# Three weight chunks loaded ahead of all else, x and the norm weights behind the second slab, layer norm and the first key projection moved in the order of work

## What was changed

The list of loads now begins with chunks 0, 11 and 4; x and the two norm-weight vectors, which came first and third, come behind the slab load called ('slab', 1). On VectorE the key weight (two tiny operations) and the three stages of the first layer norm move from ticks 1, 3, 5 and 13 to ticks 97 to 107, and its inverse root on GpSimd moves with them. On TensorE the first key-projection matmul moves from tick 26, behind the third of the first chunk's eight groups of mask products, to tick 34, behind the sixth. The other ticks up to about 107 are renumbered. The diff also brings in code for loading a chunk in halves and for chain additions by DMA; with FIRST = -1 and ADD_BY_DMA = () neither does anything. What is left of it is the form of the waits in the chain: most steps now wait for each of their producers by itself, all on the one semaphore `chained`, where they waited once before.

```diff
@@ -141,24 +141,30 @@
 SCALE_ON_ACT = [1, 4, 8, 10, 11, 14, 15]
 NORM_PARTS = 4
 NF_RING, MASK_RING, COUNT_RING, CHAIN_RING, CODE_BANKS = 5, 4, 4, 4, 3
+ADD_FROM = 0
+FIRST = -1
+HALF_PASSES = 3
+ADD_BY_DMA = ()
 TERM_STEP = [0, 1, 2, 4, 5, 8, 9]
-LOADS = [('small', 0), ('chunk', 0), ('x', 0), ('chunk', 11), ('chunk', 4), ('ctx', 0), ('first_slab', 0), ('chunk', 1),
-         ('first_slab', 1), ('chunk', 6), ('first_slab', 2), ('first_slab', 3), ('chunk', 5), ('slab', 1),
+LOADS = [('chunk', 0), ('chunk', 11), ('chunk', 4), ('ctx', 0), ('first_slab', 0), ('chunk', 1), ('first_slab', 1),
+         ('chunk', 6), ('first_slab', 2), ('first_slab', 3), ('chunk', 5), ('slab', 1), ('x', 0), ('small', 0),
          ('mask', 0), ('slab', 2), ('slab', 3), ('chunk', 3), ('slab', 4), ('chunk', 14), ('chunk', 16),
          ('slab', 5), ('chunk', 13), ('slab', 6), ('chunk', 15), ('chunk', 12), ('slab', 7), ('chunk', 8),
          ('slab', 8), ('chunk', 2), ('chunk', 9), ('slab', 9), ('slab', 10), ('slab', 11), ('slab', 12),
          ('chunk', 10), ('chunk', 7), ('slab', 13), ('slab', 14), ('slab', 15), ('slab', 16), ('slab', 17),
          ('slab', 18), ('slab', 19)]
 AT = {
-    "absmax": [2, 38, 304, 119, 22, 70, 62, 436, 238, 310, 412, 9, 208, 176, 145, 204, 156],
+    "absmax": [1, 32, 304, 119, 17, 65, 57, 436, 238, 310, 412, 5, 208, 176, 145, 204, 156],
...
-    "key_weight": [1],
-    "layer_norm": [[3, 5, 13], [687, 691, 708]],
+    "key_weight": [106],
+    "layer_norm": [[97, 98, 107], [687, 691, 708]],
...
-    "project_kv": [[26, 41, 52, 56], [82, 85, 90, 94], [106, 113, 117, 120], [134, 140, 143, 147]],
+    "project_kv": [[34, 42, 47, 51], [77, 80, 85, 89], [104, 113, 117, 120], [134, 140, 143, 147]],
...
-    "root_x": [7, 694],
+    "root_x": [103, 694],
...
+        def by_dma(k, step):
+            return step in ADD_BY_DMA and k >= ADD_FROM
+
+        def wait_chained(eng, k, step):
+
+            if by_dma(k, step):
+                eng.wait_ge(added[step], 16 * (k - ADD_FROM + 1))
+            else:
+                eng.wait_ge(chained, 1 + rank("chain", k, step))
...
                 if step == 0:
-                    wait(dve, chained, first - 1)
+                    after(k - 1, 13)
                     ins = term_of(0, side["pos"])
                 elif step == 1:
+                    after(k - 1, 11)
                     ins = term_of(1, term[:, 0, 0:cols])
                 elif step == 2:
-                    wait(dve, chained, first - 1)
+                    after(k - 1, 12 if by_dma(k - 1, 13) else 13)
                     ins = term_of(2, side["neg"])
                 elif step == 3:
-                    dve.wait_ge(chained, first + 2)
+                    after(k, 0, 1)
...
                 elif step == 6:
-                    dve.wait_ge(chained, first + 5)
+                    after(k, 2, 4)
                     ins = dve.scalar_tensor_tensor(side["neg"], side["neg"], -1.0, term[:, 1, 0:cols], op0=ALU.add, op1=ALU.add)
                 elif step == 7:
-                    dve.wait_ge(chained, first + 6)
+                    after(k, 3, 5)
                     ins = dve.tensor_tensor(side["pos"], side["pos"], term[:, 0, 0:cols], ALU.add)
...
                 elif step == 13:
-                    dve.wait_ge(chained, first + 13)
+                    after(k, 11, 12)
...
```

More of the change, by code:

```diff
@@ L152 @@
 AT = {
-    "absmax": [2, 38, 304, 119, 22, 70, 62, 436, 238, 310, 412, 9, 208, 176, 145, 204, 156],
+    "absmax": [1, 32, 304, 119, 17, 65, 57, 436, 238, 310, 412, 5, 208, 176, 145, 204, 156],
     "add_attention": [684],
-    "add_eps_k": [87, 114],
+    "add_by_dma": [],
+    "add_eps_k": [82, 114],
     "add_eps_q": [196, 231, 261, 366, 419, 479, 525, 603],
-    "add_mask": [[14, 19, 23, 32, 35, 39, 46, 50], [63, 64, 67, 73, 80, 98, 101, 105], [124, 126, 152, 157, 160, 165, 182, 186],
+    "add_half": [],
+    "add_mask": [[9, 14, 18, 26, 29, 33, 40, 45], [58, 59, 62, 68, 75, 93, 96, 102], [124, 126, 152, 157, 160, 165, 182, 186],
         [214, 216, 223, 228, 248, 253, 260, 270], [297, 299, 301, 305, 323, 355, 357, 363], [409, 415, 417, 427,
@@ L160 @@
         [681, 685, 690, 697, 702, 706, 707, 713]],
-    "chain": [[88, 93, 99, 104, 109, 112, 115, 123, 132, 137, 180, 184, 245, 251, 257], [263, 268, 271, 283, 291, 296, 298,
+    "chain": [[83, 88, 94, 101, 109, 112, 115, 123, 132, 137, 180, 184, 245, 251, 257], [263, 268, 271, 283, 291, 296, 298,
         331, 341, 344, 348, 353, 359, 367, 380], [384, 386, 394, 399, 402, 405, 406, 443, 449, 458, 462, 466,
@@ L171 @@
     "copy_v": [127, 163],
-    "count_chain": [[58, 61, 68, 72, 92, 96, 103], [234, 239, 242, 246, 269, 275, 278], [302, 306, 350, 354, 392, 396, 400], [456,
+    "count_chain": [[53, 56, 63, 67, 87, 91, 100], [234, 239, 242, 246, 269, 275, 278], [302, 306, 350, 354, 392, 396, 400], [456,
         460, 467, 476, 505, 509, 512], [528, 531, 547, 550, 584, 588, 601], [609, 618, 629, 632, 677, 682, 688],
         [712, 717, 733, 736, 740, 746, 749], [752, 755, 764, 767, 786, 789, 792]],
[L175 to L178, removed]
+    "count_half": [],
+    "count_mask": [[6, 8, 10, 16, 19, 23, 28], [31, 35, 39, 46, 48, 79, 81], [95, 130, 142, 144, 148, 153, 158], [167, 171, 175,
+        178, 181, 199, 203], [259, 284, 288, 308, 315, 322, 328], [332, 335, 338, 342, 368, 374, 382], [429,
+        434, 440, 446, 485, 494, 501], [539, 560, 563, 566, 569, 623, 639], [644, 648, 653, 657, 662, 665, 673]],
     "down": [[791, 794, 800], [802, 805, 808], [810, 812, 814], [816, 822, 823]],
@@ L194 @@
         None, None, [693, 701, 705, 709]],
-    "norm_dve": [8, 49, 319, 141, 33, 83, 79, 451, None, 325, 428, None, 229, 191, 162, None, 170],
-    "norm_k": [102, 128],
+    "norm_dve": [4, 44, 319, 141, 27, 78, 74, 451, None, 325, 428, None, 229, 191, 162, None, 170],
+    "norm_half": [],
+    "norm_k": [99, 128],
     "norm_p": [241, 307, 356, 416, 475, 535, 586, 642],
     "one_over_sum": [237, 303, 352, 410, 469, 533, 582, 640],
+    "pair_half": [],
     "project": [[279, 282, 286, 290], [333, 336, 339, 343], [390, 393, 398, 401], [452, 454, 457, 459], [513, 516, 521, 524],
@@ L205 @@
-    "root_k": [89, 116],
+    "rmax": [3, 41, 313, 135, 24, 73, 69, 448, 249, 318, 424, 13, 224, 189, 154, 222, 166],
+    "root_k": [84, 116],
     "root_q": [198, 233, 264, 369, 423, 481, 527, 606],
-    "root_x": [7, 694],
-    "safe": [4, 43, 309, 131, 27, 75, 69, 442, 244, 314, 420, 16, 217, 183, 150, 218, 161],
+    "root_x": [103, 694],
+    "safe": [2, 37, 309, 131, 21, 70, 64, 442, 244, 314, 420, 11, 217, 183, 150, 218, 161],
     "scale_act": [None, [111, 121], None, None, None, None, None, None, [720, 724]],
-    "scale_dve": [[57, 59], None, [200, 202], [274, 276], [373, 376], [482, 484], [605, 608], [664, 667]],
+    "scale_dve": [[52, 54], None, [200, 202], [274, 276], [373, 376], [482, 484], [605, 608], [664, 667]],
@@ L310, in build @@
         slab_in = [sem(f"slab_in{i}") for i in range(SLAB_RING)]
+        half_in, half_amax, half_safe, half_rmax, half_normed, half_counted, half_masked = (
+            sem(n) for n in ("half_in", "half_amax", "half_safe", "half_rmax", "half_normed", "half_counted", "half_masked"))
         ctx_in, x_in, mask_in, small_in, y_out = (sem(n) for n in ("ctx_in", "x_in", "mask_in", "small_in", "y_out"))
@@ L319, in build @@
         chain_counted, chained = sem("chain_counted"), sem("chained")
+        added = {step: sem(f"added{step}") for step in ADD_BY_DMA}
         w_turned, w_stored = sem("w_turned"), sem("w_stored")
@@ L354, in chunk_cols, with in_halves, first_cols @@
             return CHUNK if c < TILES else BLK * W3_BLOCKS[c - TILES]
+        def in_halves(a, p):
+            return a == 0 and MASK_LANE[0] == FIRST and p < HALF_PASSES
+        def first_cols(a, p):
+            return D if in_halves(a, p) else 0
         def chunk_ap(c):
@@ L398, in wait_scaled @@
             else:
-                eng.wait_ge(chained, SUM_STEPS * (CHAIN_LANE.index(c) + 1))
+                wait_chained(eng, CHAIN_LANE.index(c), SUM_STEPS - 1)
         def slab_of(name):
@@ L439, in load_chunk, with load_half @@
                     sp.wait_ge(w_turned, 1 + max(TURN_ORDER.index(("w12", before, m)) for m in range(2)))
-                sp.dma_start(chunk_ap(c), wff[:, at:at + chunk_cols(c)]).then_inc(chunk_in[c], 16)
+                lo = D if c == FIRST else 0
+                sp.dma_start(chunk_ap(c)[:, lo:], wff[:, at + lo:at + chunk_cols(c)]).then_inc(chunk_in[c], 16)
+            def load_half():
+                at = FIRST * CHUNK
+                sp.dma_start(chunk_ap(FIRST)[:, 0:D], wff[:, at:at + D]).then_inc(half_in, 16)
             for kind, n in LOADS:
@@ L444, in _ @@
                     load_chunk(n)
+                elif kind == "half":
+                    load_half()
                 elif kind == "slab":
@@ L469, in turn, with add_half @@
                 return mm
+            def add_half(i):
```

(94 more changed lines are left out.)

23 lines of the change are left out of this document (12 added, 11 removed).

## The program it belongs to

```python
x = x + xattn(_layernorm(x), ctx, mask, q_w, k_w, v_w, o_w, q_norm_w, k_norm_w)   # 32 query heads, 8 key/value heads of 128
x = x + ffn(_layernorm(x), w1, w2, w3)

# xattn: k = rmsnorm(ctx @ k_w.T); v = ctx @ v_w.T; q = rmsnorm(_layernorm(x) @ q_w.T)
#        softmax(q @ k.T / sqrt(128) + mask) @ v @ o_w.T
# ffn:   silu(x @ dq(w1).T) * (x @ dq(w2).T) @ dq(w3).T, with w1, w2 1376x512 and w3 512x1376
def nf4_quant_dequant(w):
    flat = w.reshape(-1, BLOCKSIZE)                                # blocks of 64
    absmax = jnp.max(jnp.abs(flat), axis=1, keepdims=True)
    normalized = flat / jnp.where(absmax == 0, 1.0, absmax)
    bounds = (NF4_CODE[:-1] + NF4_CODE[1:]) * 0.5
    idx = jnp.searchsorted(bounds, normalized)
    return (NF4_CODE[idx] * absmax).reshape(shape)
```

## Where the time went without the edit

| what | value |
| --- | --- |
| time, median of 3 runs | 221.73 us (lowest 221.44) |
| the profiled execution's own time | 221.86 us |
| its span, slowest core (core 3) | 220.0 us |
| spans of all cores | 217.1 to 220.0 us |
| PE / DVE / ACT busy | 198.4 / 200.8 / 192.8 us (90%, 91%, 88%) |
| DMA | 30.61 MB, mean 139 GB/s |
| granted TensorE clock | 1.0 in all 40 slices of the slowest core |

### One profiled run, no edit

The page is one execution under the profiler, slowest core; times in us unless marked ns, Lnnn a source line. Parts: engine busy times, 40 slices in busy tenths (PEclk is TensorE's granted clock), DMA queues, the critical chain, the costliest instruction groups (busy, mean ns, idle before and its releaser), DMA issues.

```text
span 220.0 us, 3160 instructions; the slowest of 8 cores (217.1 to 220.0 us)
## 1 busy us (share of the span) xinstructions
PE 198.4 (90%) x986; PEld 119.0 (54%) x986; DVE 200.8 (91%) x355; ACT 192.8 (88%) x437; POOL 16.7 (8%) x19
## 2 busy tenths in 40 slices
PE   0049899999999997999999999999899999999993
PEld 0014354544654653555555464545454557999993
DVE  0498889999999999999999999989999999899980
ACT  7079699999999999999999999999999999993501
POOL 1000002300201200011020201200100010000000
PEclk9999999999999999999999999999999999999999
DMA  4999994887861069183790730654000000000001
GB/s 58 258 182 296 315 311 153 304 286 254 280 248 67 0 198 305 72 265 119 219 326 27 231 155 0 168 215 191 0 3 0 1 0 3 1 3 0 0 3 48
DMA packets 7024, 30.61 MB, mean 139 GB/s; under 512 B 992, under 2 KB 1632, under 8 KB 4576
## 3 DMA queue, kind: packets, MB, share of 16 engines
q1 hardware_dynamic: 7008, 30.41, 43.3%
HBM read 30.15 MB, written 0.26 MB: 138 GB/s over the span
## 4 chain that ended last, share of the span: by engine, by line
ACT 42%; PE 36%; DMA 11%; issue 6%; SPq 3%; DVE 1%; ACTq 0%
ACT mask_counts L685 12%; DMA slab<-in_slabs 11%; ACT chain_counts L709 9%; PE attn_ps L562 6%; PE proj_ps L524 6%; ACT w12T L715 4%; ACT w_nat L670 4%; ACT sq_sb L733 4%; PE proj_ps L604 3%; PE attn_ps L619 3%; PE s_ps L604 3%; PE turn_ps L604 3%; PE code_ps L484 3%; ACT s_sb L778 3%; PE s_ps L543 2%
## 5 line engine op out<-in xcount | busy, mean ns | idle before, releaser
L484 PE MATMUL code_ps<-masks,ident_s 128*128 128x512 f16 x270 | 65.9, 388 | 13.9 <-DVE masks L866 13.9
L685 ACT ACTIVATE mask_counts<-w_nat 128x1024 int16<-128x1024 f32 x63 | 64.4, 1092 | 7.1 <-DVE w_nat L859 7.1
L709 ACT ACTIVATE chain_counts<-w_nat 128x1024 int16<-128x1024 f32 (+2 forms) x56 | 53.6, 1022 | 1.8 <-DVE pos L898 1.2
L484 PEld LDWEIGHTS code_ps<-masks,ident_s 128*128 128x128 f16 x270 | 26.6, 99 | 48.5 <-issue 24.3
L524 PE MATMUL proj_ps<-slab,xT 128*128 128x512 f32 x64 | 30.3, 595 | 0.5 <-DMA slab<-in_slabs 0.4
L562 PE MATMUL attn_ps<-slab,ctx_sb 128*128 128x512 f32 x64 | 29.7, 594 | 0.2 <-ACT ctx_sb L790 0.2
L874 DVE TENSOR_SCALAR masks<-mask_counts 128x1024 int16<-128x1024 int16 x63 | 26.0, 417 | 2.1 <-PE code_ps L484 1.8
L898 DVE TENSOR_SCALAR term<-chain_counts 128x1024 f32<-128x1024 int16 (+2 forms) x40 | 24.9, 644 | 0.0
L1078 POOL TENSOR_TENSOR rq<-ssq,minus_half 128x4 f32<-128x4 f32 x10 | 14.5, 1448 | 131.7 <-DVE ssq L951 105.4
L840 DVE TENSOR_REDUCE amax<-w_nat 128x16 f32<-128x1024 f32 (+2 forms) x17 | 19.8, 1170 | 4.1 <-DMA w_nat<-in_wff 4.1
L524 PEld LDWEIGHTS proj_ps<-slab,xT 128*128 128x128 f32 x64 | 11.5, 190 | 12.2 <-issue 10.6
(11 more groups left out here) (91 smaller groups left out, 322.3 us busy)
## 6 DMA issues: line engine op xcount, KB each, us to landing
slab<-in_slabs SPq DMA_DIRECT2D x19, 1024.0 KB, 7.0
w_nat<-in_wff SPq DMA_DIRECT2D x13, 512.0 KB, 7.7
w_nat<-in_wff SPq DMA_DIRECT2D x3, 480.0 KB, 8.6
slab<-in_slabs SPq DMA_DIRECT2D x4, 256.0 KB, 15.7
w_nat<-in_wff SPq DMA_DIRECT2D x1, 288.0 KB, 8.5
x_sb<-in_x SPq DMA_DIRECT2D x1, 256.0 KB, 7.1
ctx_sb<-in_ctxT SPq DMA_DIRECT2D x1, 256.0 KB, 11.1
out<-slab SPq DMA_DIRECT2D x1, 256.0 KB, 2.0
```

What stands on the lines that cost most here:

```text
L484: mm = pe.matmul(code_bank(a, h)[:, 0:hi - lo], ident_s[:, s, :], masks[:, n % MASK_RING, lo:hi], start=(i == 0), stop=(i == MASKS - 1 and ...
L685: act.activation(mask_counts[:, n % COUNT_RING, 0:chunk_cols(c)], chunk_ap(c), ACT.Relu, bias=bias, scale=scale)\
L709: act.activation(chain_counts[:, n % CHAIN_RING, 0:chunk_cols(c)], chunk_ap(c), ACT.Relu, bias=bias, scale=scale)\
```

## Timing with the edit

New time over old: 0.9915, so faster.

The changed kernel takes 220.32 us (median; lowest 219.8), where the kernel before took 222.41 us in the same comparison. The ratio is 0.9915, with a 95% interval from 0.9898 to 0.9933: 1.9 us faster.

What follows compares the result with a forecast made beforehand. The prediction took the kernel as bound by the first chunk's load at the front, then by three full engines; 221.7 - 1.9 (earlier start) + 0.5 (moved work and gaps) = 220.3 us, range 218.8 to 221.8 us.

Steps and rivals of the forecast that it cites:

- three full engines behind a front that loads bound: From 44 to 66 us ScalarE, TensorE and VectorE are all busy; only starting that stream earlier gains time.
- chunk 0 starts 0.88 us earlier by the issue: At the front, chunk 0 is issued at 0.74 instead of 1.62 us, without two norm-weight loads ahead: 0.88 us.
- x shared the DMA engines with chunk 0, worth half a microsecond to it: Loads at the front: x's 0.26 MB takes 1.0 us, half counted for chunk 0, all for the slab parts.
- the layer-norm statistics between maximum and count give 0.5 us: VectorE at the front: 0.68 us of statistics leave the path from first maximum to first count, giving about 0.5 us.
- the slab's part comes earlier by as much, so both gates move together: First slab's load, ending at 25.10 us: in earlier by about as much as ScalarE's start, some 1.9 us.
- the layer norm ran on VectorE before too, so only the key weight is new: 0.3 us, and 0.2 for gaps: VectorE's full stretch: 0.3 us lost to the moved work, plus 0.2 us for gaps while TensorE waits for slabs.
- the added waits in the chain cost nothing: Chain steps: extra waits should cost nothing, as the terms show 0.0 us of idle time ahead of them.
- The rival named for the slower side: Chunk 0 lands no earlier, layer norm paid in full in the saturated stretch, waits delay VectorE: 2 us more, 223.7 us.

## Review

### Why the prediction was right

The forecast was 220.3 us from 221.7, a gain of 1.4 us, in a range of 218.8 to 221.8. Measured were 220.32 us, and in the comparison with the kernel before a ratio of 0.9915 [0.9898, 0.9933], 1.9 us. The direction and the size were right; of the terms of the sum, the landing of the first chunk, the share of x in it and the late layer norm were mis-sized. That the sum fits so closely is in part luck, as these errors partly cancelled.

The main cause: the loads that the engines start on came earlier, and the larger share of that is the two norm-weight loads of 0.5 KB each that no longer stand ahead of the first weight chunk. Three kernels with the new order of work, timed in one comparison, show it. With all loads in their old order the ratio to the kernel before was 1.0017 [0.9984, 1.005]: reordering the work alone gave nothing. With only the two norm-weight loads moved to their late place, and x left behind the first chunk, it was 0.9959, 1.3 us less. With only x moved to its late place, and the norm weights left in front, it was 0.9987, 0.7 us less.

In the changed kernel both are moved. Against its ratio, the norm-weight loads put in front again cost 1.6 us and x put behind the first chunk again 1.0 us. By average times it is 0.8 and 0.3 us (221.2 and 220.7 against 220.4), and in the profiles the first query projection comes 0.9 and 0.3 us later. The changed kernel was timed beside other executions of the kernel before than the rest, which took 222.3 us on average and not 221.7 to 222.0, so the smaller pair may be nearer the truth; the order of the two shares is the same in both.

- Step "three full engines behind a front that loads bound": right. From 44 to 66 us all three engines are 100% busy after the change (slowest core), and only the earlier start remained. By the mean over eight cores of the profiled executions the first count was 2.9 us earlier, VectorE's fourth chunk 1.6, the first query projection 1.1, and the spans 1.1 (217.4 against 218.5 us).
- Step "chunk 0 starts 0.88 us earlier by the issue": the issue was right, but the landing gained 2.2 us (the first block maximum at 5.3 instead of 7.5 us). With only the two small loads put in front again, it went back to 7.1 us, 1.8 us for 0.9 us of issue. So the two small loads hold up what is behind them by 0.9 us beyond their issue. In the first 4 us the queues moved 25 to 54 GB/s with them in front and 110 to 162 without, by core; a part of that is the later issue. The Trainium skill, "DMA: Bandwidth & Descriptors", section Specifications, says that transfers need at least 512 B for line rate and are done by read-modify-write below; these have 4 bytes per partition. The traces agree that they are dear for their size; no run here separates that mechanism from a fixed cost of each transfer.
- Step "x shared the DMA engines with chunk 0, worth half a microsecond to it": wrong. With x right behind chunk 0 the first maximum stayed at 5.2 us. x delays only what is issued after it: VectorE's fourth chunk came at 17.5 instead of 17.0 us. The prediction counted all of x's 1.0 us for the slab parts; the last matmul of the first value projection came 0.3 us later (37.86 instead of 37.52 us).
- Step "the layer-norm statistics between maximum and count give 0.5 us": the order of size was right. From first maximum to first count it is 3.8 us before and 3.0 after: 0.75 us.
- Step "the slab's part comes earlier by as much, so both gates move together", with 1.9 us: right in kind, 2.3 us by the last matmul of the first value projection (37.5 against 39.9 us). It held only because the first key projection moved too. With that put back behind the third mask product, TensorE stood 0.3 to 2.2 us for the slab on seven of eight cores, and the kernel took 221.33 us, ratio 0.9987: 1.6 us lost by the ratios, 0.9 by the average times.
- Step "the layer norm ran on VectorE before too, so only the key weight is new: 0.3 us, and 0.2 for gaps": this was a term sized too low, and the reason given for it failed: work that ran in another place before was not free in its new one. At its new place it stretches VectorE's way from one chain step to the second key tile by 1.7 us (9.08 against 7.34 us on core 6), and TensorE waits 1.0 us for that tile on every core. I had reasoned by VectorE's sum of work. But early work is free only if a wait follows that absorbs it: VectorE, which now starts 2 us earlier, runs out of chunks and stands 1.0 to 2.5 us for the fourth one, while the layer norm is done later among full work. With x behind chunk 0 and the layer norm in that wait, TensorE's wait was gone and the kernel took 219.43 us, ratio 0.9881: less than with the same loads and the late layer norm by 1.7 us (ratios) or 1.3 us (average times). Moving only the statistics behind the first key tile brought that tile 1.0 us forward and left the time as it was (0.9912), so it is the work ahead of the second tile that counts.
- Step "the added waits in the chain cost nothing": the rows agree, with 0.0 us of idle time ahead of the chain's terms before and after. No run had this part alone.

So too small a gain at the front (1.9 us forecast, 2.9 at the first count) met too small a cost behind it (0.5 forecast; about 1.3 lost at the first query projection by the distance from the first value projection, 11.6 against 10.4 us). The rival named for the slower side, a first chunk that lands no earlier, did not happen. Of its other half, a layer norm paid in full in the full stretch, 1.3 us at the first query projection came true, out of the 1.7 us that the moved work takes on VectorE, and the gain is net of that.

The profiled pair shows less than the timed runs, 1.1 us in the mean span against 1.9 us. The profiled execution of the changed kernel was 1.1 us above its median, and its slowest core lost 1.8 us in a wait for a chunk at 79.6 to 81.4 us that cores 3 and 6 do not have. Over 17 executions of the changed kernel the mean of the cores' spans is 217.0 us, and over 42 of the kernel before, timed beside the other kernels, 218.3 us: 1.3 us. The average times of the same executions differ by 1.3 to 1.6 us (220.4 against 221.7 and 222.0). So the gain is 1.9 us by the comparison made for it and 1.3 to 1.6 us by these; what made the kernel before take 222.3 us on average in the first is open.

### What to carry to other kernels

Look at what the first compute waits for, and issue nothing ahead of it that isn't needed yet, the smallest loads included: two loads of 0.5 KB cost more here than one of 256 KB. When a front is pulled forward, follow the second and third gate (here the fourth chunk on VectorE and the first slab part on TensorE), because an engine runs into them earlier, and work that waits for a late load blocks what stands behind it in the order. Work that must be moved is best put into the wait that the change itself opens; in a stretch where every engine is full it costs most of its length (here 1.3 us of 1.7).

### What was not expected of the hardware

Two loads of 0.5 KB each at the head of the queue cost the 512 KB load behind them 1.8 us (first maximum at 7.1 against 5.3 us), of which 0.9 us are their issue. Over eight kernels the first maximum starts at 7.0 to 7.5 us in the three with these loads in front and at 5.0 to 5.3 in the five without. A 256 KB load right behind that 512 KB load cost it nothing (5.2 against 5.3 us).
